# ScalarE, not SyncE, issues the second weight transfer, on its own queue, ahead of everything else it does

## The edit

The transfer `lr0r`, the rest of row block 0, is taken out of SyncE's program and becomes the first instruction of ScalarE's, ahead of ScalarE's wait for a constant and its first activation. Its destination, its bytes and the semaphore that it raises stay. SyncE issues row block 1 directly behind `lr0f`.

```diff
@@ block.sync
             sp.dma_start(lr_raw[:, 0, NEAR + CUT:], lr0f).then_inc(first_in, 16)
-            sp.dma_start(lr_raw[:, 0, 0:NEAR + CUT], lr0r).then_inc(rest_in, 16)
 
             sp.dma_start(lr_raw[:, 1, :], lr[0]).then_inc(lr_in[1], 16)
             sp.wait_ge(rest_in, 16)
@@ block.scalar
+            act.dma_start(lr_raw[:, 0, 0:NEAR + CUT], lr0r).then_inc(rest_in, 16)
             act.wait_ge(top_exp_set, 1)
             act.activation(warm[:, :], top_exp[:, 0, 0:1], ACT.Exp).then_inc(warmed, 1)
```

## The computation

```
# layer 0: dense product plus experts of rank 16, the two best of 8 gated per token
base0  = x @ W0.T
logits = x @ Wr.T + 5 * one_hot(itok_B_0_7)       # 8 experts
gates  = softmax over the top 2 of logits, 0 elsewhere
y = x + base0 + 2 * sum_e gates[e] * (x @ A0[e].T) @ B0[e].T
# layer 1: dense product plus one labeler of rank 32, picked per row
out = y + y @ W1.T + 0.5 * (y @ A1[itok_B_0_2]) @ B1.T
```

## Baseline

| | before |
|---|---|
| median of 3 runs | 72.14 us (72.07 to 72.93) |
| the profiled execution's own time | 72.29 us |
| its span in the profile | 70.5 us |
| TensorE matmul, busy | 67.2 us, 95% |
| TensorE weight load, busy | 60.5 us, 86% |
| VectorE, busy | 44.1 us, 63% |
| ScalarE, busy | 27.9 us, 40% |
| granted TensorE clock | full speed in all 40 slices |
| queue q1 (SyncE) | 8.15 MB, 33.3% of the 16 engines' span |
| queue q10 (ScalarE) | 0.26 MB, 1.3% |

### Profiler output for the unedited kernel

How to read it: one execution, slowest core, us unless ns; L and a number is a source line. 1 busy time by engine, 2 the same in 40 slices (tenths; PEclk the granted TensorE clock), 3 DMA queues, 4 the chain that set the end, 5 groups by cost and what they waited for, 6 DMA issues and landing times.

```text
span 70.5 us, 1051 instructions
## 1 busy us (share of the span) xinstructions
PE 67.2 (95%) x385; PEld 60.5 (86%) x385; DVE 44.1 (63%) x116; ACT 27.9 (40%) x66; POOL 0.8 (1%) x8
## 2 busy tenths in 40 slices
PE   5999999999999999999999999999999999999950
PEld 2389999999999999999998888888898888889940
DVE  0086578899999920078919999995669995003200
ACT  5253756997999222233331600034260007006020
POOL 4000000000000000000000000000000000000000
PEclk9999999999999999999999999999999999999999
DMA  0989699999500000000035003500009600000932
GB/s 4 294 296 320 191 386 329 276 325 382 188 7 0 0 0 0 0 0 14 0 149 149 0 6 143 153 0 0 0 0 349 246 9 0 0 0 8 378 135 74
DMA packets 5157, 8.48 MB, mean 120 GB/s; under 512 B 704, under 2 KB 1984, under 8 KB 5152
## 3 DMA queue, kind: packets, MB, share of 16 engines
q1 hardware_dynamic: 4576, 8.15, 33.3%
q10 hardware_dynamic: 576, 0.26, 1.3%
HBM read 5.79 MB, written 2.62 MB: 119 GB/s over the span
## 4 chain that ended last, share of the span: by engine, by line
PE 95%; ACT 1%; issue 0%
PE ps L529 95%; ACT xy L335 1%
## 5 line engine op out<-in xcount | busy, mean ns | idle before, releaser
L529 PE MATMUL ps<-x_hi,mn_hi 128*128 128x512 f32 (+1 forms) x36 | 13.2, 367 | 0.0
L529 PE MATMUL ps<-x_lo,mn_hi 128*128 128x512 f32 (+1 forms) x36 | 13.2, 366 | 0.0
L529 PE MATMUL ps<-x_hi,mn_lo 128*128 128x512 f32 (+1 forms) x36 | 13.2, 365 | 0.0
L529 PE MATMUL ps<-mn_lo,x_hi 128*128 128x296 f32 x32 | 9.5, 298 | 0.0
L529 PE MATMUL ps<-mn_hi,x_lo 128*128 128x296 f32 x32 | 9.5, 298 | 0.0
L529 PE MATMUL ps<-mn_hi,x_hi 128*128 128x296 f32 x32 | 9.5, 298 | 0.0
L529 PE MATMUL ps<-r_hi,l_hi 128*128 128x288 f32 (+1 forms) x32 | 7.9, 339 | 0.0
L529 PEld LDWEIGHTS ps<-x_hi,mn_lo 128*128 128x128 f32 x36 | 6.8, 188 | 1.1
L529 PEld LDWEIGHTS ps<-x_lo,mn_hi 128*128 128x128 f32 x36 | 6.8, 188 | 1.1
L529 PEld LDWEIGHTS ps<-x_hi,mn_hi 128*128 128x128 f32 x36 | 6.8, 188 | 1.1
L529 PE MATMUL ps<-r_lo,l_hi 128*128 128x288 f32 (+1 forms) x32 | 7.6, 331 | 0.0
(11 more groups left out here) (74 smaller groups left out, 105.9 us busy)
## 6 DMA issues: line engine op xcount, KB each, us to landing
xy<-in_x SPq DMA_DIRECT2D x8, 256.0 KB, 4.4
out<-xy SPq DMA_DIRECT2D x7, 256.0 KB, 2.3
lr_raw<-in_lr SPq DMA_DIRECT2D x3, 592.0 KB, 5.0
hg_by_square<-hg_sq SPq DMA_DIRECT2D x2, 256.0 KB, 2.0
lr_raw<-in_lr0r SPq DMA_DIRECT2D x1, 320.0 KB, 3.3
lr_raw<-in_lr0f SPq DMA_DIRECT2D x1, 272.0 KB, 2.8
aw_raw<-in_aw SPq DMA_DIRECT2D x1, 272.0 KB, 4.3
b_raw<-in_b SPq DMA_DIRECT2D x1, 256.0 KB, 4.4
```

What stands on the lines that cost most here:

```text
L529: return nc.tensor.matmul(to, stationary, moving, start=start, stop=stop)
```

## Expected

The prediction took TensorE to bound the kernel and summed 72.14 us plus 0.07 us (first transfer 0.35 us late, less VectorE's 0.28 us idle) to about 72.2 us, range 71.8 to 72.7 us.

## Measured

The kernel now needs 3.1% more time.

The change made the kernel slower: 74.5 us median (74.17 to 75.06, 4 runs) against 72.1 us in the same series, ratio 1.0313 with a 95% interval of 1.0211 to 1.0414. The profiled executions took 74.29 and 72.29 us, their spans are 72.5 and 70.5 us: 2.00 us more in both.

The account below looks back on a forecast made before the run.

Parts of the forecast that it names:

- The delay of the first transfer: Start-up loads of row block 0: sharing evenly with the rest, the first transfer lands 0.35 us later, the rest 0.3 us earlier.
- the room at the start: DMA engines at the start: room at 196 GB/s from 2.0 to 2.5 us, none from 2.5 us on, at 394 GB/s.
- VectorE's wait ahead of the identity: VectorE idled 0.28 us for the rest, so a first transfer 0.35 us late pushes the identity back by only 0.07 us.
- the 60 us behind row block 0: TensorE's work after its first products: unchanged, as the change acts only on how soon those get their operands.
- The floor set by row block 1: TensorE at row block 1: high part ready at 8.19 us, begun at 8.46 us, so about 0.27 us at most gained unless it lands earlier.
- a slow first start of ScalarE's queue: Strongest way to a real loss: the rest lands 1 us late, 73.0 us; no own chance, slower by over 2% got 0.04.

## Afterwards

### Why the prediction was wrong

**The cause.** The change loses its time because TensorE gets its first operands 1.55 us later and, standing still meanwhile for 1.40 us, then works longer at half its pace. The operands are late because the first transfer (272 KB, all that TensorE needs to begin) and the second one (320 KB, the rest of the same row block) are now under way at once on two queues. The kernel is slower by 3.1% (74.5 against 72.1 us, ratio 1.0313, 1.0211 to 1.0414), 2.00 us in the profiled executions, and all of it is lost before TensorE begins the second of the four row blocks of weights, row block 1. With the change in place and three more of the products of constants that TensorE runs until its data comes, so that it had no gap, the kernel took 72.71 us, ratio 1.0022 (0.9982 to 1.0062): nearly all of the loss is gone though the first transfer still landed at 4.65 us instead of 3.52 us. The delay is not free there either: row block 1 begins 0.54 us later than before, and 0.65 us of the 1.19 us by which the products started later were made up by a pace quicker than that of the kernel before. A kernel whose first transfer landed at 4.70 us and whose TensorE had the gap took 74.26 us.

**The delay of the first transfer was mis-sized; this step failed first.** The prediction held that the engines have room at the start (196 GB/s from 2.0 to 2.5 us) that a second queue would fill, so that the first transfer would land 0.35 us later and the rest 0.3 us earlier. They landed 1.56 us later (5.08 against 3.52 us) and 0.7 us later (5.24 against 4.53 us). In bytes the share was about right: when the last packet of the first transfer ended, at 3.14 us before and 4.58 us after, 0.39 and 0.65 MB had moved, 0.26 MB more, where the prediction counted 272 KB. But at the 394 GB/s of its own row those bytes take 0.66 us, not 0.35 us; it reached the smaller figure by counting on the room at the start, and gave no working for it. The bytes that did not move at the start cost about as much again (next paragraph). On one queue the first transfer's packets go ahead: 0.19 MB had moved at 2.62 us, when the first packet of the rest began, and all of it was the first transfer's. With two queues both were under way from 2.17 us on, and they landed within 0.2 us of each other. That this sharing is the cause the runs show: with all three transfers on ScalarE's queue the first landed at 3.57 us; with ScalarE issuing the rest 0.45 us later, at 3.57 us; with only an 8 KB transfer on the second queue, at 3.49 us; with the two transfers swapped between the queues, at 4.70 us. The Trainium skill, page "DMA: Bandwidth & Descriptors", section "Issuing engines are not separate DMA queues", says that transfers run on the same 16 DMA engines and interleave, and that issuing from several engines saves only the time of the issue; the trace agrees: the issue came 0.44 us earlier, both queues' packets ran side by side, and the rest landed 0.7 us later.

**The room at the start was not room.** The 196 GB/s were read as a lack of work. With more work there the engines moved 73 GB/s in that stretch, at a busy share of 0.77, and 194 KB from 2.0 to 3.5 us in place of 472 KB. The 278 KB that are missing take another 0.7 us at 394 GB/s, so that both terms together, estimated from these rows at 1.4 us, come near the 1.44 us by which the last packet was late. Where the start was less slow the first transfer was less late: with the two transfers swapped 376 KB moved from 2.0 to 3.5 us and it landed at 4.70 us. What slows the packets was not found.

**VectorE was not the only one behind the transfer.** The prediction let 0.28 us of the delay vanish in VectorE's wait ahead of the identity and never asked whether TensorE itself had time to spare. It had none: before, its chain was one unbroken piece from 0.77 us, with the first real product at 3.98 us, right behind the constants. The 1.55 us by which that product moved (to 5.53 us) became time lost on TensorE.

**TensorE's pace was left out of the sum.** Before, products of 288 columns start 0.24 us apart until about 5.9 us, 1,200 columns a us and so the lower clock level, 1.2 GHz; then four of 384 columns take 0.69 us. With the change the slow starts go on beyond 8 us, and the same four take 0.91 us. What TensorE did ahead of these products differs in one thing: it worked without a gap from 0.77 us, or stood still from 4.13 to 5.53 us. The granted clock reads 1.00 throughout both stretches and doesn't show it. With the kernel before given such a gap, by four products of constants fewer and nothing else, the four products took 1.11 us, row block 1 began 0.90 us later and the kernel took 0.86% longer (interval 0.39 to 1.33%). The Trainium skill, page "TensorE: Matmul & The Clock Gate", section "Part 1: The HAM clock gate", has an idle array run at 1.2 GHz and a busy one at 2.4 GHz; the starts agree with both figures: before, products of 288 columns 0.24 us apart, and behind them six of 384 columns in 0.96 us, 2,400 columns a us.

**What held.** TensorE bounds the kernel and the 60 us behind row block 0 kept their work: the chain's last line starts 2.00 us later, as row block 1 does. The floor set by row block 1 held too: with all three transfers on ScalarE's queue TensorE waited for its high part and began it at 8.43 us. The only way to a real loss that the prediction named, a slow first start of ScalarE's queue, is refuted: with all three transfers on that queue the kernel was as fast as with SyncE's (ratio 1.0001, 0.9951 to 1.0052). Even that way was put at 73.0 us, so nothing in its account reaches the 74.5 us that were measured.

### What to carry to other kernels

The transfer that the first work waits for should have the DMA engines to itself: keep the next one behind it on the same queue. On a second queue, an issue at the same time takes its share of the engines and delays the first; one 0.45 us later left the first alone here (3.57 us), but its own bytes then shared the engines with row block 1, and the kernel still took 1.15% longer than with one queue. Before a start-up transfer is moved, read what TensorE does until it lands, and fill that time with products of constants to the end: a gap also costs behind its end, by the slower pace. The pace is read from the starts of equal products, as the column of the granted clock may say 1.00 at either.

### What the runs showed of the hardware

- Two large transfers issued at the same instant at the start of the program moved fewer bytes together than one queue did alone: 194 KB from 2.0 to 3.5 us after the change against 472 KB before. With the two swapped it was 0.5 x (82 + 272 + 397) = 376 KB. The slow packets were on SyncE's queue both times. With 0.45 us between the issues it was 0.5 x (252 + 369 + 424) = 523 KB, so the effect was there only when the two large ones were issued together. Its cause stays open.
- Three products of constants more brought a kernel whose real work begins 1.0 to 1.4 us after the old ones end from 2.45% (transfers swapped) or 3.1% (the change itself) above the kernel before to 0.2% above it, and four fewer cost the kernel before 0.86%. The granted clock of the profile reads 1.00 in the first 12 us of all these traces.
- Where the pace rises is not fixed to one place. With all three transfers on ScalarE's queue and the same seven products of constants, two products of 288 columns started at 4.80 and 4.94 us, 0.14 us apart, when the kernel before still took 0.24 us. The sizes read from single profiled executions (0.45, 0.90 and 1.33 us) carry this spread; the ratios, over several runs, show the direction by themselves.
